# Nine rows per partition in one transfer per bucket, in the bucket sums of a graph network

### Which function is being tuned?

```python
m0 = w0 * sd * sh0                                   # sd, vd: features of the edge's dst node
m1 = w3 * jnp.sum(vd * sh1[:, None, :], -1) * INV_SQRT3
mv0 = (w1 * sd)[:, :, None] * sh1[:, None, :]
mv1 = w2[:, :, None] * vd * sh0[:, :, None]
mv2 = w4[:, :, None] * jnp.cross(vd, sh1b) * INV_SQRT2
mid_s = jnp.concatenate([m0, m1], -1)
mid_v = jnp.concatenate([mv0, mv1, mv2], 1)
ns = jax.ops.segment_sum(mid_s, edge_src, num_segments=N) / np.sqrt(AVG_NEI)
nv = jax.ops.segment_sum(mid_v, edge_src, num_segments=N) / np.sqrt(AVG_NEI)
out_s = ns @ W2_0 / np.sqrt(96) + sc_s
out_v = jnp.einsum('nuc,uv->nvc', nv, W2_1) / np.sqrt(128) + sc_v
```

### What does the change do?

Two constants are changed. A bucket's first 9 x 128 rows come in one transfer, partition p taking the rows 9p to 9p + 8, where three transfers each gave it three consecutive rows. The buffers, the bytes, the visits and the 64 last rows stay. Everything that was done per transfer follows the constants: the wait of SyncE before a load (`CHUNK * (j + 1)` visits of the bucket two before), the semaphore of a load, and VectorE's wait for it (at every visit with `i % CHUNK == 0`).

```diff
@@ -54,8 +54,8 @@
 NO_NODE = 4096
 QUARTERS = P // WINDOW
 BUCKET_ROUNDS = -(-BUCKETS // QUARTERS)
-CHUNK = 3
-CHUNKS = 3
+CHUNK = 9
+CHUNKS = 1
 LAST_ROWS = 64
 VISITS = CHUNK * CHUNKS + 1
 CAP = CHUNK * CHUNKS * P + LAST_ROWS
```

### What does the profiler show before the change?

One profiled execution on the slowest core, in us unless ns is written; L12 is line 12 of the kernel. 1 busy time (PEld: TensorE's weight loads), 2 busy tenths in 40 slices (PEclk: granted clock), 3 DMA queues, 4 the chain that ended last, 5 costly groups with the idle time before them and its releaser, 6 DMA issues. The chain is left out here.

```text
span 3906.1 us, 81946 instructions
## 1 busy us (share of the span) xinstructions
PE 3101.5 (79%) x17933; PEld 1921.9 (49%) x17933; DVE 2381.0 (61%) x7908; ACT 1797.8 (46%) x7260; POOL 1698.6 (43%) x1815
## 2 busy tenths in 40 slices
PE   0877777777777676999999388888888798888876
PEld 0555454455545454666666244444444454444445
DVE  8456665666666555555555446666666666666665
ACT  6333433434433333111111246666666666666664
POOL 0255555555555555000000235555555555555551
PEclk9988988988888888999999579888999988999997
DMA  2255555555554555999998022222222222222232
GB/s 98 99 178 184 183 167 181 178 181 176 181 183 165 176 176 178 354 347 344 347 341 291 11 49 58 55 54 53 56 57 54 54 55 54 56 57 56 54 54 38
DMA packets 336097, 549.97 MB, mean 141 GB/s; under 512 B 169334, under 2 KB 234952, under 8 KB 335912
## 3 DMA queue, kind: packets, MB, share of 16 engines
q1 hardware_dynamic: 242984, 304.73, 26.1%
q0 software_dynamic: 93056, 244.62, 19.7%
HBM read 367.13 MB, written 181.99 MB: 141 GB/s over the span
## 5 line engine op out<-in xcount | busy, mean ns | idle before, releaser
L548 POOL DMA_INDIRECT gath<-table,key x864 | 841.7, 974 | 777.7 <-DMA key<-in_keys 361.6
L811 POOL DMA_INDIRECT rows<-sums x806 | 797.6, 990 | 599.0 <-DVE sums L999 369.0
L617 ACT ACTIVATE mid<-sw,rec 128x64 f32<-128x64 f32 x2592 | 665.7, 336 | 303.2 <-PE psum L586 195.3
L586 PE MATMUL psum<-mid,one_hot 128*128 128x384 f32 x1728 | 703.7, 534 | 1.4 <-DVE mid L693 1.4
L654 DVE TENSOR_TENSOR sums<-psum,sums 128x384 f32 x432 | 240.9, 558 | 521.5 <-PE psum L586 332.2
L1123 PE MATMUL psum<-sums 128*32 128x256 f32 (+3 forms) x7840 | 478.5, 364 | 21.9 <-DVE sums L1205 21.7
L566 PE MATMUL psum<-radial,w_radial_in 10*100 10x256 f32 x864 | 308.2, 438 | 235.8 <-DMA key<-in_keys 217.4
L1205 DVE SCALAR_TENSOR_TENSOR sums<-sums 128x128 f32<-128x128 f32 x980 | 336.0, 350 | 184.1 <-PE psum L1123 102.2
L574 PE MATMUL psum<-w_mlp_out,hidA 100*128 100x192 f32 x1728 | 435.8, 379 | 12.7 <-ACT hidA L607 11.9
L994 DVE TENSOR_TENSOR sums<-psum,sums 128x256 f32<-128x256 f32 x404 | 171.9, 426 | 428.1 <-ACT sums L901 332.1
L863 PE MATMUL psum<-w_mlp_out,sums 128*128 128x448 f32 x808 | 419.7, 605 | 0.0
(11 more groups left out here) (207 smaller groups left out, 4130.9 us busy)
## 6 DMA issues: line engine op xcount, KB each, us to landing
sums<-rows SPq DMA_DIRECT2D x294, 631.5 KB, 6.7
same<-in_dst_halves SPq DMA_DIRECT2D x34, 768.0 KB
mid<-in_dst_halves SPq DMA_DIRECT2D x34, 768.0 KB
sums<-table SPq DMA_DIRECT2D x202, 80.0 KB
gath<-table,key POOLq DMA_INDIRECT x864
rows<-sums POOLq DMA_INDIRECT x806
sums<-rows SPq DMA_DIRECT2D x98, 105.2 KB, 6.9
rec<-in_rec SPq DMA_DIRECT2D x432, 22.0 KB
```

The costliest lines, as they stand in the source:

```text
L548: pool.indirect_dma_start(gath[:, u, j, :], None, table, bass.IndirectOffsetOnAxis(ap=key[:, u, j, gather_col:gather_col + 1], axis=0),).t ...
L586: mm = pe.matmul(ps_sum[u % 2], one_hot[:, u % 2, j, :], mid[:, u % 2, j, 0:D_MID], start=j == 0, stop=j == PAIR - 1)
L617: last = act.activation(mid[:, u % 2, j, 96 * (c + 1):96 * (c + 1) + MUL_S], sw[:, j, :], ACT.Copy, scale=rec[:, u, j, SH + c:SH + c + 1])
L811: pool.indirect_dma_start(rows, bass.IndirectOffsetOnAxis(ap=row_at[:, u % 3, g:g + 1], axis=0), rows_out[:, u % 3, g, :], None,).then_inc ...
```

### How long did it take before?

| What | Value |
|---|---|
| Median of 3 runs | 3906.28 us (3901.19 to 3915.81) |
| Profiled execution | 3907.92 us, its span 3906.1 us |
| TensorE busy | 3101.5 us (79%) |
| VectorE busy | 2381.0 us (61%) |
| Matmuls of the visits, L1123 | 478.5 us |

### What did the forecast say?

A two-bucket loop of load, visits and release was taken to bound the stage: 13.85 us, 7.2 us a bucket with odd projections, taken as 7.05. 98 x 1.12 = 110 us plus 4 us gave 4018 us, range 3960 to 4065.

### Faster or slower?

Slower: a run takes 5.5% more time than it did.

The changed kernel takes 4132.83 us (median of 10 runs, 4092.15 to 4148.5) against 3913.56 us before (10 runs): ratio 1.0547, 95% interval 1.0504 to 1.0589. It is slower by about 219 us, nearly twice the 112 us that were forecast (4018 against 3906).

What follows compares the result with a forecast made beforehand.

Steps and rivals of the forecast that it cites:

- Direction: Whole kernel: slower by over 0.5%, chance 0.92; within 0.5%, 0.06; faster by over 0.5%, 0.02.
- main mechanism: Bucket-summing stage: late release and waiting for all nine rows make a loop over two buckets, 13.85 us, 6.9 us a bucket.
- TensorE sets the pace at 5.93 us a bucket: Bucket-summing stage before the change: ten visits take 4.85 us, transposes and projection 1.08 us; VectorE hardly waits for transfers.
- the DMA engines have little room: Bucket-summing stage before the change: 2.05 MB a bucket at 346 GB/s also takes 5.93 us.
- The load lands 2.2 + 5.6 = 7.8 us after its issue: Single transfer of a bucket's rows: 2.2 us fixed plus 5.6 us of data for 1.94 MB at 346 GB/s.
- a first transfer said to be alone: First 646 KB load before the change: 4.1 us from issue to landing, 1.9 us data, so 2.2 us fixed.
- The first target 0.5 us: Loop of two buckets: the first target adds 0.5 us after the load has landed.
- nine visits with the transposes and the projection 5.45 us: Loop of two buckets: nine visits at 0.485 us each plus 1.08 us for transposes and projection.
- the release 0.1 us: Loop of two buckets: releasing the buffer for its next load adds about 0.1 us.
- 0.6 us more on odd buckets: The 2.4 us projection falls only on odd buckets, so their loop is longer and sets 7.2 us a bucket.
- Longer descriptors may carry a little more than 346 GB/s: Loads in the bucket-summing stage: slightly faster data, so 7.05 us a bucket is taken instead of 7.2 us.
- TensorE may lose some of its full clock: Bucket-summing stage: TensorE, now waiting some of each bucket, may slow; covered only by the range's upper part, up to 4065 us.

### Why was the prediction wrong?

Direction and main mechanism were right; the size was about half of what was measured (112 us forecast, 219 us measured: 3913.56 us before, 4132.83 us after).

**Main cause, measured.** Two waits became coarse together. A bucket's buffer is reloaded only after nine visits, and its visits start only after all nine rows of a partition have landed. With two buffers that is a closed loop of release, whole load and nine visits for every two buckets. Putting just these two waits into the kernel before, with its three transfers kept, gave 4112.26 us against 3917.89; the late release alone gave 3929.33 and the coarse wait alone 3973.53. The two waits together therefore cost 194 us. About 22 us are left for the single transfer with its longer pieces, with an uncertainty of about 20 us. The stage's step, from one bucket's load to the next one's, went from 574.1 / 97 = 5.92 us to 789.8 / 97 = 8.14 us, and 97 x 2.22 = 215 us is nearly the whole loss.

**TensorE sets the pace at 5.93 us a bucket, and the DMA engines have little room: right.** When the transfers were asked for later, DMA fell from 347 to 247 GB/s; what counted was how long one load takes, not the mean throughput.

**The load lands 2.2 + 5.6 = 7.8 us after its issue: a little low.** Measured: a median of 8.2 us, 0.2 us more a bucket. The 2.2 us of it rested on a first transfer said to be alone; the trace before has three transfers issued within 1.41 us there, so neither the 4.1 us nor the 2.2 us is the time of a lone transfer. Each load of an odd bucket also overlaps with the next one of the other buffer; whether that adds to it is not shown.

**The first target 0.5 us, nine visits with the transposes and the projection 5.45 us, the release 0.1 us, and 0.6 us more on odd buckets: right at full clock.** These make 6.65 us from landing to release, that is until the buffer's next load is issued, for the odd buckets (those of the second buffer). With two unused matmuls put into TensorE's gap ahead of each odd bucket, which kept the granted clock at 1.00, it took 5.49 us on average without the projection and 8.06 us with it, 6.8 us together. In the changed kernel the waits do stand ahead of the odd buckets, of which every second one carries the projection. The terms gave 7.2 us a bucket; the run with the clock at 1.00 has 722.6 / 97 = 7.45, and the longer landing is most of the difference.

**Longer descriptors may carry a little more than 346 GB/s, so 7.05 us a bucket in place of 7.2: wrong.** The whole load took longer than the sum said, not less. This took 0.15 x 98 = 15 us off the forecast. The Trainium skill, DMA: Bandwidth & Descriptors, section Anatomy of one DMA, has a fit of about 2.0 us plus the bytes at 436 GB/s for transfers issued from GpSimd; for 1.94 MB that is an estimate of 6.4 us. These loads come from SyncE and took 8.2 us; the measurement decides.

**TensorE may lose some of its full clock, left to the upper part of the range (to 4065 us): the step that failed.** It was named but not priced. The gaps ahead of the odd buckets are 3.0 us on average (2.2 to 3.6), and around most of them the granted clock fell from 1.00 (2.4 GHz) to 0.50 (1.2 GHz) and stayed there for some 3 to 6 us after the rows had landed. The visits on the critical loop thus began at half the clock. In the stage of the changed kernel 38 of 45 odd buckets took longer from landing to release than they do at the full clock: 7.39 us on average without the projection in place of 5.49, and 8.98 with it in place of 8.06. Holding the clock at 1.00 with two unused matmuls took the kernel from 4124.73 to 4073.17 us on one chip. In the traces the step goes from 7.45 us to 8.14 us, 0.69 x 98 = 68 us. The Trainium skill, TensorE: Matmul & The Clock Gate, section HAM oscillation — how this bites in real kernels, describes the same pattern: a wait for a transfer inside a loop throttles TensorE again, so each next piece of work starts cold. The trace agrees for most buckets, 38 of 45, and the clock was 0.88 over the stage, 1.00 before the change.

The clock is not the whole error: with it held at 1.00 the kernel still took 172 us more than the kernel before (4073.17 against 3901.69), where the forecast had 112. The shares are 114 us forecast (98 x 1.12, plus 4 us for the first load; on 3906 us that makes 4020, and 4018 was stated), 15 us for the discount, about 25 us for the loop of 7.45 instead of 7.2 us, and 68 us for the clock: 222 us, where 219 were measured. That the sum comes out so close is partly luck, as the last split isn't settled: the traces give 68 to 82 us for the clock, the whole times 52 us with an uncertainty of some 30 us.

### What carries over to other kernels?

When transfers are merged, write down both things that become coarse: when the buffer may be filled again and when the first consumer may start. With two buffers the pace is (time from issue to landing + time from landing to release) / 2, and here each of the two was about 8.2 us on average where the compute alone took 5.9 us a bucket. If either wait stays fine-grained, most of the loss is avoided: here 11 us with the late release alone and 56 us with the coarse wait alone, against 194 us with both. If such a loop leaves TensorE a gap, look at the granted clock in windows of 1 us: where it falls, the first work after the gap (here 3 to 6 us of it) runs at half the clock, and that work is just what the loop waits for.

### What did the runs show of the hardware?

- Useless work made the kernel faster: four unused matmul instructions (1.88 us) ahead of every second bucket took 52 us off, and left the granted clock at 1.00 where it had been 0.88. Ten of them (4.29 us) kept the clock at 1.00 as well, but ended after the rows had landed, and nothing was gained (4138.59 us).
- TensorE's granted clock fell from 1.00 to 0.50 around idle gaps as short as 2.2 us (the one that ended at 1749.45 us of the changed kernel's trace), and stayed at 1.00 through others of the same stage: 7 of 45 odd buckets were not slowed.
- A matmul of 128x480 in f32 is two instructions here, 10 in 4.29 us for five calls.
- At the stage's start the first of three 646 KB transfers landed after 4.1 us, and in the changed kernel the first one of 1.94 MB after 8.4 us: 4.3 us more for 1.29 MB more, some 300 GB/s, although windows of 1 us show 409 and 419 GB/s while a load runs. In both, further transfers were issued within 2 us of the first.
